# Attention output normalised in column layout, with transfers in place of two rounds of transposes

**Profiler page.** How to read it: one execution, slowest core, us unless ns; L and a number is a source line. 1 busy time by engine, 2 the same in 40 slices (tenths; PEclk the granted TensorE clock), 3 DMA queues, 4 the chain that set the end, 5 groups by cost and what they waited for, 6 DMA issues and landing times.

```text
span 1755.4 us, 39150 instructions
## 1 busy us (share of the span) xinstructions
PE 1676.9 (96%) x13568; PEld 1122.5 (64%) x13568; DVE 1372.5 (78%) x5131; ACT 1115.6 (64%) x1608; POOL 1039.7 (59%) x1582
## 2 busy tenths in 40 slices
PE   4899999999999999999999999999999999999986
PEld 3566666666666666666666666666666666666644
DVE  4777878888778888787888787888778888788862
ACT  3366666666666666666666666666666666666643
POOL 6466566556665656666655656655656655656521
PEclk9899999999999999999999999999999999999988
DMA  4421333332233331233332133332133332133300
GB/s 119 105 57 48 81 98 97 97 86 55 58 96 98 98 95 53 62 86 97 98 98 70 44 83 98 98 97 66 48 83 98 98 98 69 50 78 98 86 14 25
DMA packets 68355, 139.70 MB, mean 80 GB/s; under 512 B 7744, under 2 KB 42688, under 8 KB 68160
## 3 DMA queue, kind: packets, MB, share of 16 engines
q1 hardware_dynamic: 65856, 136.15, 30.7%
q10 hardware_dynamic: 2304, 1.05, 0.2%
HBM read 18.61 MB, written 16.78 MB: 20 GB/s over the span
## 4 chain that ended last, share of the span: by engine, by line
PE 85%; DMA 9%; DVE 2%; POOL 2%; ACT 1%; issue 1%; ACTq 0%; POOLq 0%; DVEq 0%
PE bank L586 38%; PE attn L658 16%; PE top L618 14%; PE score L635 9%; DMA q_stack<-shifts 9%; PE bank L701 2%; PE bank L683 2%; PE bank L706 2%; PE bank L716 2%; DVE top L547 1%; ACT shifts L442 0%; ACT probs L458 0%; POOL rows L316 0%; DVE maxes L547 0%; POOL rstd L310 0%
## 5 line engine op out<-in xcount | busy, mean ns | idle before, releaser
L547 DVE CUSTOM_DVE_ANT_0 top<-top,causal 128x512 f32<-128x512 f32 (+3 forms) x2048 | 950.7, 522 | 331.0 <-PE top L618 316.4
L458 ACT ACTIVATE probs<-score 128x1024 f32<-128x1024 f32 x640 | 661.7, 1034 | 249.1 <-PE score L635 232.1
L360 POOL TENSOR_SCALAR_AFFINE_SELECT probs<-probs 128x256 f32<-128x256 f32 (+1 forms) x896 | 396.0, 455 | 652.1 <-ACT probs L458 646.4
L618 PE MATMUL top<-k_stack,q_stack 63*128 63x512 f32 (+3 forms) x2048 | 345.5, 374 | 12.5 <-DVE maxes L547 12.0
L658 PE MATMUL attn<-probs,v_ones 128*17 128x512 f32 (+3 forms) x4096 | 332.4, 443 | 0.9 <-POOL probs L360 0.9
L635 PE MATMUL score<-q_stack,k_stack 64*128 64x512 f32 (+3 forms) x2048 | 291.8, 327 | 28.6 <-DMA q_stack<-shifts 20.4
L547 DVE DVE_READ_ACCUMULATOR2_ANT maxes<- 128x1 f32 x2048 | 291.3, 142 | 0.0
L618 PEld LDWEIGHTS top<-k_stack,q_stack 63*128 63x128 f32 x2048 | 178.0, 186 | 160.1 <-issue 90.6
L635 PEld LDWEIGHTS score<-q_stack,k_stack 64*128 64x128 f32 x2048 | 181.8, 187 | 50.7 <-DMA q_stack<-shifts 27.9
L658 PEld LDWEIGHTS attn<-probs,v_ones 128*17 128x17 f32 x4096 | 93.2, 98 | 91.5 <-issue 55.0
L586 PE MATMUL bank<-xs,w_q 128*128 128x512 f32 x384 | 110.2, 424 | 10.7 <-POOL xs L320 9.1
(11 more groups left out here) (77 smaller groups left out, 2145.7 us busy)
## 6 DMA issues: line engine op xcount, KB each, us to landing
q_stack<-split_a SPq DMA_DIRECT2D x192, 256.0 KB, 5.8
k_stack<-split_b SPq DMA_DIRECT2D x192, 256.0 KB, 7.0
x_in<-x SPq DMA_DIRECT2D x32, 512.0 KB, 4.3
out<-total SPq DMA_DIRECT2D x32, 512.0 KB, 2.9
q_stack<-shifts ACTq DMA_DIRECT2D x128, 8.0 KB
probs<-wq_t SPq DMA_DIRECT2D x1, 256.0 KB, 4.1
probs<-wk_t SPq DMA_DIRECT2D x1, 256.0 KB, 4.2
probs<-wv_t SPq DMA_DIRECT2D x1, 256.0 KB, 5.4
```

The source lines that it names most:

```text
L360: ins = nc.gpsimd.affine_select(out=view, in_=view, compare_op=ALU.is_ge, fill=0.0, base=0, pattern=[[0, view.shape[1]], [1, P]], channel_ ...
L458: nc.scalar.activation(probs[:, (NS * b + j) % NPB, :, :], score[:, :, :], ACT.Exp).then_inc(exp_done, 1)
L547: ins = nc.vector.tensor_tensor_reduce(out=part, in0=part, in1=causal[:, SEQ - keys:SEQ], scale=1.0, scalar=LOWEST, op0=ALU.add, op1=ALU.m ...
L618: ins = nc.tensor.matmul(top[u][:, at:at + keys], qs[rows_of, at_pair, tile * P:(tile + 1) * P], ks[rows_of, at_pair, 0:keys], start=True, ...
```

**Old kernel.**

| quantity | value |
|---|---|
| time, median of 3 runs | 1753.52 us (1752.84 to 1760.91) |
| the profiled execution's own time | 1757.18 us |
| its span in the trace | 1755.4 us |
| TensorE (PE) busy, matmuls | 1676.9 us, 96% |
| VectorE (DVE) busy | 1372.5 us, 78% |
| ScalarE (ACT) busy | 1115.6 us, 64% |
| GpSimd (POOL) busy | 1039.7 us, 59% |
| transfers of SyncE's and ScalarE's queues | 30.7% and 0.2% of 16 DMA engines' span |
| mean granted TensorE clock | 0.987 of full speed |

**Reference program.**

```python
xn = layernorm(x)                                  # x: [32, 512, 256], float32
q, k, v = per-head projections of xn               # 16 heads, 16 features each
attn = softmax(where(causal, q @ k.T * 0.25, -inf))
a = einsum('hdv,bhsv->bsd', o_w, attn @ v)
prev = xn shifted by one token, zeros first
xr = mu_r * xn + (1 - mu_r) * prev
xk = mu_k * xn + (1 - mu_k) * prev
f = sigmoid(xr @ W_r.T) * (square(relu(xk @ W_k.T)) @ W_v.T)
out = x + a + f
```

**Patch.** Works `ot`, `den` and `oc` go, and with them 24 transposes per batch. SyncE moves the 16 rows of each head out of `o_cols` into `o_c`, where all 256 features of the batch lie in two chunks of 128 partitions, and the denominators into `dens`. VectorE inverts `dens` in one instruction (`recip`); SyncE gathers the inverses into `inv_rows`, one row per head, and spreads each row over that head's 16 partitions of `o_inv`; VectorE multiplies (`mult`), ScalarE and VectorE split the product into high and low parts (`hi_o`, `lo_o`), and `op` follows. SyncE's order in a turn becomes: queries into the stack, the last group's denominators and heads, keys into the stack, the inverses, and then this batch's first groups. The tables move other works by a step or so, the banks are dealt out anew, the rows of the output weight are reordered, and ahead of the first batch the clearing of stacks and the first rows move between GpSimd and VectorE.

```diff
@@ -74,27 +74,27 @@
         0: [("v", 0, 1)],
         1: [("s", 1, 0)],
         2: [("v", 1, 1)],
-        3: [("ot", 0, -1), ("ot", 1, -1)],
         4: [("kf", 0, 1)],
         5: [("kf", 1, 1)],
-        6: [("s", 2, 0), ("ot", 2, -1), ("ot", 3, -1)],
+        6: [("s", 2, 0)],
         7: [("r", 0, 1)],
         8: [("xT", 0, 2), ("xT", 1, 2)],
         9: [("r", 1, 1)],
         10: [("wv", 0, 1)],
-        11: [("s", 3, 0), ("oc", 0, -1), ("oc", 1, -1)],
+        11: [("s", 3, 0)],
         12: [("wv", 1, 1)],
         13: [("q", 0, 2)],
-        14: [("op", 0, -1)],
-        15: [("op", 1, -1)],
+        14: [("q", 1, 2)],
+        15: [("op", 0, -1)],
         16: [("s", 0, 1)],
-        17: [("q", 1, 2)],
+        17: [("op", 1, -1)],
         18: [("k", 0, 2)],
         19: [("k", 1, 2)],
     }
     ACT_WORK = {
         0: [("k", 1, 1)],
-        2: [("s", 1, 0), ("shift", 1, 0), ("v", 0, 1), ("copy", 3, -1)],
+        1: [("v", 0, 1)],
+        2: [("s", 1, 0), ("shift", 1, 0), ("copy", 3, -1)],
         3: [("v", 1, 1), ("hi_r", 0, 1)],
         4: [("hi_r", 1, 1)],
         5: [("kf", 0, 1)],
@@ -103,32 +103,33 @@
         8: [("r", 0, 1), ("square", 1, 1)],
         10: [("r", 1, 1), ("xT", 0, 2)],
         11: [("xT", 1, 2)],
-        12: [("s", 3, 0), ("shift", 3, 0), ("oc", 0, -1), ("copy", 1, 0)],
-        13: [("oc", 1, -1)],
+        12: [("s", 3, 0), ("shift", 3, 0), ("copy", 1, 0)],
+        13: [("hi_o", 0, -1), ("hi_o", 1, -1)],
         14: [("q", 0, 2)],
-        16: [("hi_k", 0, 2)],
+        15: [("q", 1, 2)],
         17: [("s", 0, 1), ("shift", 0, 1), ("copy", 2, 0)],
-        18: [("q", 1, 2), ("hi_k", 1, 2)],
+        18: [("hi_k", 0, 2)],
+        19: [("k", 0, 2), ("hi_k", 1, 2)],
+    }
+    DVE_WORK = {
+        0: [("k", 1, 1), ("mix_r", 0, 1)],
+        1: [("mix_r", 1, 1), ("stats", 0, 2)],
+        2: [("stats", 1, 2), ("stats", 2, 2)],
+        3: [("stats", 3, 2), ("moments", 0, 2), ("moments", 1, 2), ("moments", 2, 2), ("moments", 3, 2), ("ln", 0, 2)],
+        6: [("recip", 0, -1)],
+        10: [("mult", 0, -1)],
+        11: [("wv", 0, 1)],
+        12: [("mult", 1, -1)],
+        13: [("wv", 1, 1), ("lo_o", 0, -1)],
+        14: [("lo_o", 1, -1), ("q", 0, 2)],
+        15: [("q", 1, 2)],
+        16: [("mix_k", 0, 2), ("op", 0, -1)],
+        17: [("mix_k", 1, 2)],
+        18: [("op", 1, -1)],
         19: [("k", 0, 2)],
     }
-    DVE_WORK = {
-        0: [("k", 1, 1), ("mix_r", 1, 1)],
-        1: [("stats", 0, 2), ("stats", 1, 2)],
-        2: [("stats", 2, 2), ("stats", 3, 2)],
-        3: [("moments", 0, 2), ("moments", 1, 2), ("moments", 2, 2), ("moments", 3, 2), ("ln", 0, 2)],
-        4: [("den", 0, -1), ("den", 1, -1), ("ot", 0, -1), ("ot", 1, -1)],
-        7: [("den", 2, -1), ("den", 3, -1), ("ot", 2, -1), ("ot", 3, -1)],
-        11: [("wv", 0, 1)],
-        12: [("oc", 0, -1)],
-        13: [("oc", 1, -1), ("wv", 1, 1)],
-        14: [("q", 0, 2)],
-        15: [("mix_k", 0, 2), ("op", 0, -1)],
-        16: [("op", 1, -1)],
-        17: [("mix_k", 1, 2)],
-        18: [("q", 1, 2)],
-        19: [("k", 0, 2), ("mix_r", 0, 2)],
-    }
     POOL_WORK = {
+        0: [("lo_k", 1, 1)],
         4: [("rstd", 0, 2), ("lo_r", 0, 1)],
         5: [("lo_r", 1, 1), ("rows", 0, 2)],
         6: [("rows", 1, 2), ("square", 0, 1)],
@@ -139,20 +140,17 @@
         12: [("x", 1, 2)],
         13: [("d", 0, 2)],
         14: [("d", 1, 2)],
-        16: [("res", 0, 1), ("res", 1, 1)],
-        17: [("lo_k", 0, 2)],
-        18: [("res", 2, 1), ("res", 3, 1)],
-        19: [("lo_k", 1, 2)],
+        17: [("res", 0, 1), ("res", 1, 1)],
+        18: [("lo_k", 0, 2)],
+        19: [("res", 2, 1), ("res", 3, 1)],
     }
 
 
...
+        o_c = sb("o_c", [P, CH, SEQ], f32)
+        o_inv = sb("o_inv", [P, CH, SEQ], f32)
+        dens = sb("dens", [P, HALF], f32)
+        inv_rows = sb("inv_rows", [HEADS, SEQ], f32)
...
@@ -271,24 +274,61 @@
                     r = HALF * par + SHIFT_ROW
                     sp.dma_start(k_stack[parity][r:r + 1, :, :].bitcast(f32), ones[:, :]).then_inc(ones_in[parity], 16)
 
-            def stack(p, parity):
-                if early(p, 2):
-                    fill_ones(parity)
+            def stack(kind, p, parity):
+                dst, src, terms, done = {"q": (q_stack[parity], split_a, (0, 0, 1), q_stacked),
+                                         "k": (k_stack[parity], split_b, (0, 1, 0), k_stacked)}[kind]
                 if has(p - 2):
                     sp.wait_ge(score_filled, NS * (p - 1))
-                for kind, dst, src, terms, done in (("q", q_stack[parity], split_a, (0, 0, 1), q_stacked),
-                                                    ("k", k_stack[parity], split_b, (0, 1, 0), k_stacked)):
-                    for m in range(CH):
-                        sp.wait_ge(drained[kind, m], p + 1)
-                    for n, part in enumerate(terms):
-                        for par in range(2):
-                            rows_of = slice(HALF * par + n, HALF * (par + 1), STEP)
-                            sp.dma_start(dst[rows_of, :, :].bitcast(f32),
-                                         src[HALF * par:HALF * (par + 1), part, :, :].bitcast(f32)).then_inc(done, 16)
+                for m in range(CH):
+                    sp.wait_ge(drained[kind, m], p + 1)
+                for n, part in enumerate(terms):
+                    for par in range(2):
+                        rows_of = slice(HALF * par + n, HALF * (par + 1), STEP)
+                        sp.dma_start(dst[rows_of, :, :].bitcast(f32),
+                                     src[HALF * par:HALF * (par + 1), part, :, :].bitcast(f32)).then_inc(done, 16)
+
+            def move_dens(p, g):
+
+                e, c = g // 2, g % 2
+                sp.wait_ge(o_copied, GROUPS * p + g + 1)
+                wait(sp, inv_rows_in, 16 * p)
+                sp.dma_start(dens[HALF * c + 32 * e:HALF * c + 32 * (e + 1), :], o_cols[DH::32, g, :]).then_inc(den_in, 16)
+
+            def move_heads(p, e):
+
+                sp.wait_ge(o_copied, GROUPS * p + 2 * e + 2)
+                wait(sp, o_split, CH * p)
+                for quad in range(4):
+                    r = HALF * e + DH * quad
+                    sp.dma_start(o_c[r:r + DH, :, :], o_cols[32 * quad:32 * quad + DH, 2 * e:2 * e + 2, :]).then_inc(o_in, 16)
+
+            def spread_inverses(p):
+                sp.wait_ge(inv_ready, p + 1)
+                wait(sp, o_inv_in, 32 * p)
+                sp.dma_start(inv_rows[:, :], dens[:, :]).then_inc(inv_rows_in, 16)
+                sp.wait_ge(inv_rows_in, 16 * (p + 1))
+                wait(sp, o_scaled, CH * p)
+                for c in range(CH):
+                    sp.dma_start(o_inv[:, c, :], inv_rows[8 * c:8 * c + 8, :].unsqueeze(1).to_broadcast([8, DH, SEQ])
+                                 ).then_inc(o_inv_in, 16)
 
             def turn(b, parity):
                 if has(b + 1):
-                    stack(b + 1, 1 - parity)
+                    if early(b + 1, 2):
+                        fill_ones(1 - parity)
+                    stack("q", b + 1, 1 - parity)
+                if has(b - 1):
+                    move_dens(b - 1, 3)
+                    move_heads(b - 1, 1)
+                if has(b + 1):
+                    stack("k", b + 1, 1 - parity)
+                if has(b - 1):
+                    spread_inverses(b - 1)
+                if has(b):
+                    move_dens(b, 0)
+                    move_dens(b, 1)
+                    move_heads(b, 0)
+                    move_dens(b, 2)
                 if has(b - 1):
                     for m in range(CH):
...
+            nc.gpsimd.memset(k_stack[0][:, :, :].bitcast(f32), 0.0).then_inc(stacks_cleared[0], 1)
             work("rstd", 0, 0, 0)
-            for t in range(TILES):
-                work("rows", t, 0, 0)
-            nc.gpsimd.memset(q_stack[0][:, :, :].bitcast(f32), 0.0).then_inc(stacks_cleared[0], 1)
-            nc.gpsimd.memset(k_stack[0][:, :, :].bitcast(f32), 0.0).then_inc(stacks_cleared[0], 1)
             nc.gpsimd.memset(v_ones[0][:, :, :, :], 1.0).then_inc(v_cleared[0], 1)
             nc.gpsimd.memset(v_ones[1][:, :, :, :], 1.0).then_inc(v_cleared[1], 1)
             run(turn)
...
-                if kind == "oc":
-                    nc.scalar.copy(mix_k[:, 0, m, :], src[:, :]).then_inc(o_hi, 1)
+                if kind == "hi_o":
+
+                    if has(p + 2):
+                        act.wait_ge(filled["kf", 1], p + 3)
+                    else:
+                        act.wait_ge(filled["op", 1], p)
+                    act.wait_ge(o_scaled, CH * p + m + 1)
+                    nc.scalar.copy(mix_k[:, 0, m, :], o_c[:, m, :]).then_inc(o_hi, 1)
...
                 if kind == "copy":
-                    if has(p - 1):
-                        act.wait_ge(filled["ot", TILES - 1], p)
+                    wait(act, den_in, 16 * GROUPS * p)
```

(66 more changed lines are left out.)

**Forecast.** TensorE was taken to set the pace, busy 1676.9 of 1755.4 us. From 1753.5 us, minus 102.7 (transposes), plus 32 (waits), minus 7 (clearings), plus 5 (end) gave about 1681 us, range 1655 to 1730 us.

**Outcome.** Slower: a run takes 8.4% more time than it did.

The changed kernel took 1902.7 us (median of 4, 1899.4 to 1907.37), the one before 1753.18 us (median of 4) beside it: a ratio of 1.0843, 95% interval 1.0812 to 1.0874. The forecast was 1681 us.

What follows compares the result with a forecast made beforehand.

Steps and rivals of the forecast that it cites:

- The work taken off TensorE: 24 transposes per batch leave TensorE: 68.7 us for outputs into token layout, 34.0 us for the way back, 102.7 us in all.
- 1 us a batch of new waits: Waits on transfers, with the second shift meeting k_stack and output transposes no longer covering shifts: some 32 us in all.
- the price of the inverses' transfers: Before VectorE's product at step 10, two transfers in a row behind k_stack, within about 1 us per batch put back.
- fifteen small transfers: Per batch, fifteen small transfers enter the same queue as the stacks; the waiting put back was about 1 us per batch.
- The slower case: Inverses land some 5 us after step 10 each batch, VectorE holds up the maxima: about 1810 us; chance of slower 0.09.
- the 7 us forecast for clearings that leave GpSimd's chain: Ahead of the first batch, clearing two stacks leaves GpSimd's chain, 3.45 us each: about 7 us saved.
- the 5 us that the prediction added for the longer path through transfers: At the end of the kernel, the last batch's longer path through transfers costs about 5 us.

**Why the prediction was wrong.**

**The main cause.** The spread of the inverses, from 16 neighbouring partitions to 128, moves 0.5 MB at 49 GB/s and takes about 10 us with hardly anything else under way. It lands after VectorE has reached the product that needs it: VectorE waits 175.8 us in 32 batches, TensorE waits 128.1 us for VectorE's maxima (12.0 us before), and after each of these pauses TensorE works at half clock for some microseconds. With the same transfers issued but not waited for, the change took 0.9583 of the time before. With the rows of inverses four partitions apart, and nothing else altered, it took 0.9604 of it, against 1.0843 as it stood.

**The work taken off TensorE: the right net saving, partly by luck.** The prediction set 102.7 us of transposes, or 3.2 us a batch, against 1 us a batch of new waits, a saving of 2.2 us. With the rows of inverses four apart it comes out so. Over 27 batches, from one load of inputs to another, TensorE is busy as follows, first in the kernel before, then with rows four apart (stretch, its length, busy time of TensorE, its weight loads, VectorE, ScalarE and GpSimd, then granted clock, share of the DMA engines, GB/s):

```profile
172.83:1585.42 1412.59, 1389.36 (x11450) 934.14 (x11449) 1146.72 (x4321) 934.82 (x1350) 866.70 (x1324) 1.00 0.33 82
...
162.53:1515.53 1353.00, 1319.29 (x10802) 868.85 (x10801) 1132.29 (x4186) 927.35 (x1352) 875.06 (x1323) 1.00 0.43 108
```

A batch takes 50.1 us against 52.3 us before. But TensorE's busy time fell by 2.6 us a batch (51.5 to 48.9) and not by 3.2, and its idle time rose by 0.4 us and not by 1: both terms were some 0.6 us too large, and the two errors cancel. The whole sum without a late spread was near as well: 0.9604 of the 1753.18 us before would be 1683.8 us, against the 1681 us forecast. The new waits are not those of the forecast either. The waits for shifts fell from 20.4 us in the whole run to a single one of 2.2 us in the changed kernel, since the first shift now goes out ahead of the key stack and the second, issued at 981.14 us, finds that stack's traffic nearly over. Instead TensorE's waits for ScalarE's exponentials rose from 5.1 to 36.9 us. One such place in the changed kernel's timeline (start, length, what; brackets hold idle time before):

```profile
912.01 0.59 ACT L443 COPY v_ones<-bank 128x512 f32<-128x512 f32 x1 [2.70 <-PE attn L705]
912.49 1.03 ACT L501 ACTIVATE probs<-score 128x1024 f32<-128x1024 f32 x1
...
913.58 0.50 PE L682 MATMUL score<-q_stack,k_stack 64*128 64x384 f32 x4 [1.05 <-ACT probs L501]
```

The copy of the values, one step earlier than before, waits 2.70 us for TensorE, the exponential comes behind it, and the score matmul waits 1.05 us. That this copy is the cause is read from the order of the records and was not tried.

**The step that failed: the price of the inverses' transfers.** The prediction counted the gathering and the spreading among fifteen small transfers, two in a row behind the key stack, inside that 1 us a batch, and gave them no price of their own. But the spread is two transfers of 256 KB. The queue was not the trouble: the gathering was issued at 980.82 us, as soon as VectorE had the inverses, and the key stack's traffic was over by 983 us when the spread was issued at 983.81 us. VectorE needed the result 6.2 us later, at 990.01 us, and had it 11.8 us later. The transfer itself was slow. The query stack's transfers read 64 partitions each and reached 283 to 333 GB/s; each of the spread's two reads eight neighbouring ones, 16 times over. With eight rows four apart, and the same share of the DMA engines (0.53 after 0.45), the rate was 141 GB/s, and 116 GB/s with rows eight apart. Too few paths out of the source memory would explain all three in order, which was not measured apart; too few engines do not.

The Trainium skill ("SBUF — State Buffer", section on the DMA port swizzle) states that partitions in fours share one of 16 ports, those 32 apart the same one, and that a port carries about 27 GB/s. By it eight neighbouring rows reach two ports, an estimate of 54 GB/s, and half a megabyte needs an estimate of 9.7 us; the 49 GB/s and 10 us measured agree. Rows eight apart reach four ports, an estimate of 109 GB/s against the 116 GB/s measured. By the same mapping rows four apart reach eight ports, but the rate rose only to 141 GB/s; what limits it there no run here shows.

**The slower case was named, with too small a price.** The prediction gave about 1810 us for inverses that land 5 us late in each batch, and 9 chances in 100 for slower. The delay was 5.5 us on average, but the time was 1902.7 us, above all because that sum had no term for the clock: it charged TensorE the whole delay, of which it waited out 3.7 us a batch, and nothing for the matmuls behind each pause. Against the kernel with rows four apart the span is 205.9 us longer (1897.4 - 1691.5): 117.4 us more of TensorE waiting for maxima, 81.4 us more of it being busy with the same matmuls (1678.7 - 1597.3), and 7.1 us of other things. The busy part is the clock: in the changed kernel the granted clock was 0.50 from 996 to 1002 us, at the end of a pause of 4.16 us and behind it, and 12 matmuls took 2.93 instead of 1.67 us. When the pause was filled with 24 repeated matmuls per batch, TensorE's group for them grew from 143.4 to 200.4 us, the mean clock rose from 0.938 to 0.977, and the ratio fell from 1.0843 to 1.0540, with VectorE waiting as long as ever (173.2 us).

The Trainium skill ("TensorE: Matmul & The Clock Gate", section on HAM oscillation) describes this: a loop that pauses for a transfer in each round starts each round at the lower clock. The trace agrees: the granted clock fell to 0.50 with each of 30 pauses between 140 and 1800 us.

**Start and end.** The first projections start 7.7 us earlier (16.84 against 24.58 us), near the 7 us forecast for clearings that leave GpSimd's chain. At the end, the way from the last copy of heads to the last sum took longer than the forecast allowed: in the kernel with rows four apart it runs from 1668.06 to 1687.43 us, 19.4 us, where before it took from 1740.41 to 1751.30 us, 10.9 us; 8.5 us more in place of the 5 us that the prediction added for the longer path through transfers.

**What to carry to other kernels.**

Price a transfer by which partitions it reads as well as by its bytes: here replicating eight neighbouring rows went at 49 GB/s, and spacing the rows four partitions apart, with nothing else altered, turned a change from 8.4% slower to 4.0% faster. When an engine that works in order is to wait for a transfer, ask how late it may land before the busiest engine stops. A pause of TensorE costs more than its length if the clock falls in it, so a sum for such a pause needs a term for the matmuls that follow.

**What the hardware did that was not expected.**

- Eight source rows spread 16 times each: 49 GB/s when they are neighbours, 141 GB/s when four partitions apart, 116 GB/s when eight apart, at DMA shares of 0.45, 0.53 and 0.48.
- After a TensorE pause of 4.16 us the granted clock was 0.50 for some 6 us, and it fell so with each of 30 such pauses; over the kernel this made the same matmuls 81.4 us longer. Repeating 24 matmuls per batch ahead of the pause took the ratio from 1.0843 to 1.0540.
